# A top-2 mixture of experts routed batch by batch into fixed regions, on one core

## What was changed

Each expert owns a region of 2,048 slot rows, so a slot is the expert's region plus the running count of the batches so far, and needs no totals. Statistics, turn, score, pick, count and slots are done for a batch at a time: in the first feed-forward batches 0 to 2 inside the attention of the next batch, in the second batch 0 inside retention's last batch, then 1 and 2 together, then 3. Scatters follow each group. ScalarE multiplies the gate into the rows before the scatter, so a row carries only its home behind it, and the units read no gates. The shared expert runs on 512 tokens at once, from the transposed rows that the router uses, and not as units. The units read from a table where their tile begins. All slot rows (19,456 for each feed-forward, formerly 5,120) are cleared at the start. Loops in the attention's and retention's ScalarE, GpSimd and VectorE code, and in the result scatters, are unrolled.

```diff
-    RW = D + 3
+    RW = D + 1
+    CW = 4
+    REG = NT * P
+    ROWS = (E - 1) * REG + NS * P
+        GROUPS = [((0,), (1,), (2,), (3,)), ((0,), (1, 2), (3,))]
+        def route_pick_dve(f, q):
...
+            dve.wait_ge(S["sc_out"], rq)
+            for k in range(2):
+                ve.tensor_reduce(top[:, k, 0:n], sc[:, 0:n, :], AX.X, ALU.max)
...
+        def route_slots_dve(f, q):
...
+            ve.wait_ge(S["cnt_out"], rq)
+            ve.tensor_tensor(cnt[:, 0:n, :], cnt[:, 0:n, :],
+                             eoff[:, :].rearrange("p (t e) -> p t e", t=1).to_broadcast([P, n, E]), ALU.add)
...
+        def route_count_pe(pe, f, q, small):
...
+            te.matmul(small[:, 0:n * E], causal, either[:, 0:n, :].rearrange("p t e -> p (t e)"),
+                      start=True, stop=False)
...
+            for t in range(n - 1):
+                last = te.matmul(small[:, (t + 1) * E:n * E].rearrange("p (t e) -> p t e", e=E), ones[:, :],
+                                 either[:, t:t + 1, :].to_broadcast([P, n - 1 - t, E]), start=False,
+                                 stop=(t == n - 2))
...
+        def route_gates_act(act, f, q):
...
+                    for k in range(2):
+                        last = se.activation(rows_of[f][b][:, k, t, 0:D], plain_of[f][b][:, t, :], ACT.Copy,
+                                             scale=gts[:, k, i * TT + t:i * TT + t + 1])
...
+        def scatter_pool(pool, f, q, pairs):
+            if 0 in pairs:
+                pool.wait_ge(S["routed"], sum(len(GROUPS[e]) for e in range(f)) + q + 1)
+                pool.wait_ge(S["rows_gated"], sum(len(GROUPS[e]) for e in range(f)) + q + 1)
+                pool.wait_ge(zeroed[f], 16)
+            for i in pairs:
...
         def attn_pe(pe):
...
+                if b > 0 and g == 1:
+                    route_turn_pe(pe, 0, b - 1, TURN_A)
+                elif b > 0 and g == 2:
+                    route_score_pe(pe, 0, b - 1, TURN_A)
+                elif b > 0 and g == 3:
+                    route_count_pe(pe, 0, b - 1, TURN_A)
...
         def attn_act(act):
...
+                    elif at == 3 and b > 0 and g == 2:
+                        route_gates_act(act, 0, b - 1)
...
         def attn_pool(pool):
...
                 for g in range(HG):
                     mask(s, g)
+                    if b > 1 and at < 2:
+                        scatter_pool(pool, 0, b - 2, (at * HG + g,))
...
+        def shared_mid_pe(pe, f, b, c):
...
+            te.matmul(own[0][:, :], wff[:, U - 1, c * P:(c + 1) * P], turned_of[f][b], start=True, stop=True)
+            te.matmul(own[1][:, :], wff[:, U - 1, FF + c * P:FF + (c + 1) * P], turned_of[f][b],
+                      start=True, stop=True).then_inc(S["s_mids"], 1)
...
+        def meet_dve(f):
+            final = len(GROUPS[f]) - 1
+            if f == 0:
+                route_stats_dve(3)
+                route_deviations_dve()
+                route_normalise_dve(0, 3)
+                shared_hide_dve(0, 0, 0)
+                shared_hide_dve(0, 0, 1)
+            shared_hide_dve(f, 1, 0)
+            if f == 1:
+                route_slots_dve(1, 1)
+            else:
+                shared_add_dve(0, 0)
+            route_pick_dve(f, final)
+            shared_hide_dve(f, 1, 1)
+            shared_add_dve(f, 1)
+            shared_hide_dve(f, 2, 0)
+            route_slots_dve(f, final)
+            shared_hide_dve(f, 2, 1)
+            route_map_dve(f, SMALL)
+            shared_hide_dve(f, 3, 0)
+            shared_add_dve(f, 2)
+            shared_hide_dve(f, 3, 1)
+            shared_add_dve(f, 3)
+            ve.drain()
...
         def units_sp(sp, f):
...
+                    sp.load(held[k], rowbase[0:1, bass.ds(j, 1)])
+                    at = bass.RuntimeValue.of_register_unchecked(held[k], min_val=0, max_val=ROWS - P)
+                    sp.wait_ge(S["u_copied"], base + j + 1)
+                    sp.dma_start(xs[:, k, :], xg[f][bass.ds(at, P), :]).then_inc(loaded[k], 16)
...
         def retain_dve(dve):
...
                 for t in range(TT):
+                    if final and t == 2:
+                        route_pick_dve(1, 0)
+                    elif final and t == 3:
+                        route_slots_dve(1, 0)
...
             sp.wait_ge(S["zero_set"], 1)
             for f in range(2):
+                n, w = ROWS // (CW * P), CW * RW
+                sp.dma_start(xg[f].rearrange("(j p c) w -> p j (c w)", p=P, c=CW),
+                             bass.AP(blank[:, :, :].tensor, blank[:, :, :].offset,
+                                     [blank[:, :, :].ap[0], [0, n], [1, w]])).then_inc(zeroed[f], 16)
```

More of the change, by code:

```diff
@@ L88, in hybrid_block_kernel @@
         ones = sb("ones", [P, P])
-        zrow = sb("zrow", [P, D + 2])
-        homes = sb("homes", [P, 2 * NT + NS], I32)
-        home = sb("home", [P, NB], I32)
+        blank = sb("blank", [P, CW, RW])
+        homes = sb("homes", [P, NS], I32)
+        rowbase = sb("rowbase", [P, NS], I32)
+        eoff = sb("eoff", [P, E])
+        counts = sb("counts", [P, B + 1, E])
+        GT = 2 * TT
+        sc = sb("sc", [P, GT, E])
+        cnt = sb("cnt", [P, GT, E])
+        pick = sb("pick", [P, 2, GT, E])
+        either = sb("either", [P, GT, E])
+        tmpe = sb("tmpe", [P, GT, E])
+        best = sb("best", [P, GT])
+        top = sb("top", [P, 2, GT])
+        gts = sb("gts", [P, 2, GT])
+        slotf = sb("slotf", [P, 2, GT])
         st6 = sb("st6", [P, NT + 1, 6])
@@ L167, in hybrid_block_kernel @@
         stored_y = [sem(f"stored_y{k}") for k in range(4)]
+        zeroed = [sem(f"zeroed{f}") for f in range(2)]
         fetched = [sem(f"fetched{b}") for b in range(B)]
@@ new lines, in hybrid_block_kernel, with rows_view, plain_view @@
+        W3 = WR + WX + T
+        def rows_view(v):
+            return v.rearrange("p (k t w) -> p k t w", k=2, t=TT)
+        def plain_view(v):
+            return v.rearrange("p (t d) -> p t d", t=TT)
+        assert all((b + 1) * W3 <= (b + 1) * NG * TT * HG * VW for b in range(B))
+        assert B * (WR + WX) + (B - 1) * T <= STEPS * TT * P
+        rows_of = [[rows_view(big[:, b * W3:b * W3 + WR]) for b in range(B)],
+                   [rows_view(late_room[:, b * WR:(b + 1) * WR]) for b in range(B)]]
@@ new lines, in route_pick_dve, with each @@
+        def route_pick_dve(f, q):
+            g = GROUPS[f][q]
+            n = len(g) * TT
+            rq = sum(len(GROUPS[e]) for e in range(f)) + q + 1
+            def each(v):
+                return v.rearrange("p (t e) -> p t e", e=1).to_broadcast([P, n, E])
+            dve = ve
+            dve.wait_ge(S["sc_out"], rq)
+            for k in range(2):
+                ve.tensor_reduce(top[:, k, 0:n], sc[:, 0:n, :], AX.X, ALU.max)
+                ve.drain()
+                ve.tensor_tensor(tmpe[:, 0:n, :], sc[:, 0:n, :], each(top[:, k, 0:n]), ALU.is_equal)
+                ve.drain()
+                ve.tensor_tensor(tmpe[:, 0:n, :], tmpe[:, 0:n, :],
+                                 order.rearrange("p (t e) -> p t e", t=1).to_broadcast([P, n, E]), ALU.mult)
+                ve.drain()
+                ve.tensor_reduce(best[:, 0:n], tmpe[:, 0:n, :], AX.X, ALU.max)
+                ve.drain()
+                ve.tensor_tensor(pick[:, k, 0:n, :], tmpe[:, 0:n, :], each(best[:, 0:n]), ALU.is_equal)
+                ve.drain()
+                if k == 0:
+                    ve.scalar_tensor_tensor(sc[:, 0:n, :], pick[:, 0, 0:n, :], LOW, sc[:, 0:n, :],
+                                            ALU.mult, ALU.add)
+                    ve.drain()
+            ve.tensor_tensor(either[:, 0:n, :], pick[:, 0, 0:n, :], pick[:, 1, 0:n, :], ALU.add)\
+                .then_inc(S["picked"], 1)
+            ve.drain()
+            before, upto = counts[:, g[0], :], counts[:, g[-1] + 1, :]
+            ve.tensor_reduce(upto, either[:, 0:n, :].rearrange("p t e -> p e t"), AX.X, ALU.add)
+            ve.drain()
+            last = ve.tensor_tensor(upto, upto, before, ALU.add)
+            if g[-1] == B - 1:
+                last.then_inc(S["totalled"], 1)
+            ve.drain()
@@ new lines, in route_slots_dve @@
+        def route_slots_dve(f, q):
+            g = GROUPS[f][q]
+            n = len(g) * TT
+            rq = sum(len(GROUPS[e]) for e in range(f)) + q + 1
+            at = g[0] * TT
+            ve.wait_ge(S["cnt_out"], rq)
+            ve.tensor_tensor(cnt[:, 0:n, :], cnt[:, 0:n, :],
+                             eoff[:, :].rearrange("p (t e) -> p t e", t=1).to_broadcast([P, n, E]), ALU.add)
+            ve.drain()
+            for k in range(2):
+                ve.tensor_tensor(pick[:, k, 0:n, :], pick[:, k, 0:n, :], cnt[:, 0:n, :], ALU.mult)
+            ve.drain()
+            for k in range(2):
+                ve.tensor_reduce(slotf[:, k, 0:n], pick[:, k, 0:n, :], AX.X, ALU.add)
+            ve.drain()
```

(274 more changed lines are left out.)

501 lines of the change are left out of this document (179 added, 322 removed).

## The computation

```python
scores_aE = x_aD @ router_DE                        # 2048 tokens, 8 experts
topv_aK, topi_aK = jax.lax.top_k(scores_aE, 2)
masked_aE = full(-inf).at[arange(a)[:, None], topi_aK].set(topv_aK)
gates_Ea = sigmoid(masked_aE).T                     # 0 for an expert that is not picked
routed_in_EaD = x_aD[None] * gates_Ea[:, :, None]
mid_EaF = einsum('ead,edf->eaf', routed_in_EaD, w_in_eDF)       # F = 256
sw_EaF = einsum('ead,edf->eaf', routed_in_EaD, w_swiglu_eDF)
out_EaD = einsum('eaf,efd->ead', silu(mid_EaF) * sw_EaF, w_out_eFD)
shared_aF = silu(x_aD @ w_in_shared_FD.T) * (x_aD @ w_swiglu_FD.T)
out_aD = shared_aF @ w_out_shared_DF.T + out_EaD.sum(0)
x = x + attn_a(layernorm(x)); x = x + ffn(layernorm(x))
x = x + attn_b(layernorm(x)); x = x + ffn(layernorm(x))
```

## The kernel as it stood

| | |
|---|---|
| Time, median of 3 | 799.62 us (797.45 to 802.77) |
| Profiled execution, its time and its span | 802.05 us, 800.3 us |
| Busy: PE, DVE, ACT, POOL | 605.2, 469.2, 276.5, 336.6 us |
| 363.5 to 408.2 us: PE, DVE, POOL busy | 30.57, 22.58, 30.85 us |
| 408.2 to 482 us: PE, DVE, POOL busy | 73.10, 49.59, 33.38 us |
| 500 to 636 us: PE, DVE, ACT busy, granted clock | 90.72, 84.47, 36.93 us, 0.74 |
| 657.8 to 702.3 us: PE, DVE, POOL busy | 30.86, 22.50, 30.66 us |

### Its profile

One profiled execution on the slowest core, in us unless ns is written; L12 is line 12 of the kernel. 1 busy time (PEld: TensorE's weight loads), 2 busy tenths in 40 slices (PEclk: granted clock), 3 DMA queues, 4 the chain that ended last, 5 costly groups with the idle time before them and its releaser, 6 DMA issues.

```text
span 800.3 us, 14877 instructions
## 1 busy us (share of the span) xinstructions
PE 605.2 (76%) x3758; PEld 358.1 (45%) x3759; DVE 469.2 (59%) x1557; ACT 276.5 (35%) x721; POOL 336.6 (42%) x534
## 2 busy tenths in 40 slices
PE   3665439999999999946869993668667439599990
PEld 2232114555555555543535662335345435355660
DVE  7888852435546445455636663555667656356662
ACT  1654312444444444222324552334321113235550
POOL 5455424555555555406724554112111007624451
PEclk9988656999999999966969997689876558889996
DMA  8996000000000000002222224000000003122216
GB/s 301 168 118 18 0 0 1 1 1 2 1 1 1 1 2 1 1 0 78 71 54 70 70 63 129 0 2 2 1 1 2 0 10 101 52 61 66 70 56 171
DMA packets 55744, 34.96 MB, mean 44 GB/s; under 512 B 15249, under 2 KB 52753, under 8 KB 55441
## 3 DMA queue, kind: packets, MB, share of 16 engines
q1 hardware_dynamic: 51088, 24.82, 15.8%
q0 software_dynamic: 4608, 9.54, 3.8%
HBM read 16.25 MB, written 15.95 MB: 40 GB/s over the span
## 4 chain that ended last, share of the span: by engine, by line
PE 53%; DVE 22%; POOL 8%; issue 8%; DVEq 3%; DMA 3%; SPq 1%; ACT 1%; POOLq 0%; ACTq 0%
PE bank L574 10%; PE bank L984 10%; POOL slot_rows L895 7%; PE bank L588 7%; PE bank L563 5%; PE bank L598 4%; PE bank L998 4%; PE bank L1326 2%; PE bank L991 2%; PE bank L979 2%; DVE nt L194 1%; DVE nt L192 1%; PE bank L1310 1%; DMA qks<-results 1%; PE bank L1364 1%
## 5 line engine op out<-in xcount | busy, mean ns | idle before, releaser
L639 ACT ACTIVATE probs<-bank 128x512 f32<-128x512 f32 (+1 forms) x192 | 87.1, 526 | 145.8 <-PE bank L563 143.3
L984 PE MATMUL bank<-wff,big 128*128 (+1 forms) x224 | 130.1, 665 | 0.2
L906 POOL DMA_INDIRECT results<-big,home x80 | 76.6, 957 | 95.7 <-DVE home L1089 87.9
L659 POOL TENSOR_SCALAR_AFFINE_SELECT probs<-probs 128x128 f32<-128x128 f32 (+1 forms) x192 | 59.1, 330 | 97.1 <-ACT probs L639 96.8
L574 PE MATMUL bank<-probs,big 128*64 128x256 f32 (+3 forms) x512 | 86.2, 460 | 1.0 <-POOL probs L659 1.0
L1038 ACT ACTIVATE big<-bank,big 128x256 f32<-128x256 f32 x80 | 38.0, 475 | 98.6 <-PE bank L984 98.6
L998 PE MATMUL bank<-wfo,big 128*128 (+1 forms) x448 | 69.4, 277 | 2.6 <-ACT big L1049 1.6
L664 POOL TENSOR_TENSOR first_two<-probs 128x384 f32<-128x384 f32 x64 | 63.9, 999 | 10.5 <-issue 10.5
L1068 DVE COPY big<-big 128x2 f32<-128x2 f32 x112 | 22.8, 204 | 71.4 <-PE bank L979 71.1
L979 PE MATMUL bank<-cst,big 128*128 128x128 f32 x112 | 34.3, 306 | 38.8 <-DMA big<-slot_rows 20.5
L1281 POOL TENSOR_SCALAR_AFFINE_SELECT big<-big 128x512 f32<-128x512 f32 x32 | 19.7, 639 | 98.0 <-ACT big L1418 98.0
(11 more groups left out here) (220 smaller groups left out, 1106.0 us busy)
## 6 DMA issues: line engine op xcount, KB each, us to landing
big<-slot_rows SPq DMA_DIRECT2D x80, 65.5 KB
slot_rows<-zrow SPq DMA_DIRECT2D x2, 2600.0 KB, 31.3
qks<-results SPq DMA_DIRECT2D x16, 256.0 KB, 4.9
wff<-in_ffn_in SPq DMA_DIRECT2D x1, 2304.0 KB, 12.9
results<-big,home POOLq DMA_INDIRECT x80, 2.2
wfo<-in_ffn_out SPq DMA_DIRECT2D x1, 1152.0 KB, 12.6
big<-big SPq DMA_DIRECT2D x16, 65.5 KB
big<-qks SPq DMA_DIRECT2D x16, 65.5 KB
```

The costliest lines, as they stand in the source:

```text
L639: se.activation(probs[:, g, 512 * c:512 * c + WIDTH[c]], SB[c][:, 0:WIDTH[c]], ACT.Exp).then_inc(S["expd"], 1)
L659: last = ge.affine_select(out=blk, in_=blk, compare_op=ALU.is_ge, fill=0.0, base=0, pattern=[[0, n], [1, P]] if n > 1 else [[1, P]], chann ...
L906: nc.gpsimd.indirect_dma_start(yg[f][:, :], bass.IndirectOffsetOnAxis(home[:, k:k + 1], 0), ys[:, k, :], None).then_inc(stored_y[k], 16)
L984: te.matmul(MID[k][:, :], xT[:, k, :], wff[:, w, :], start=True, stop=True)\
```

## Forecast, written ahead of the run

Two stretches before the routed units were to decide, with attention and units bound by TensorE. Gains of 25 and 13 us (38), less 18 given back (9 and 3 in attention, 6 in retention), is 20: 780 us, range 758 to 800.

## On the chip

New time over old: 1.027, so slower.

The changed kernel takes 822.75 us (median of 4, 819.17 to 824.62) where the kernel before took 801.19 beside it: the ratio is 1.027 (95% interval 1.0212 to 1.0329). It is slower by 2.7%; forecast were 780 us and a gain.

The account below looks back on a forecast made before the run.

Parts of the forecast that it names:

- waits on copies and gates in the attention: In the attention, waits on copies and gates for the early routing were to add about 3 us in all.
- 9 us for the routing's own matmuls in the attention: Four turns, four scores and the counts lengthen the TensorE-saturated attention by about 3 us a batch, 9 in all.
- 25 us gained between the attention and the first routed unit: First feed-forward, 67 us before: 22 + 8 x 1.22 + 5 is 37 us, perhaps stretched to about 42.
- 13 us gained in the second feed-forward: From retention's last add to the first routed unit: 17 + 24 x 1.22 + 6, about 53 us.
- 6 us lost in retention: In retention, VectorE's pick and slots and TensorE's small matmuls for batch 0 add some 6 us.
- The longer clearing of the slot rows hides under the attention; units are as before: Clearing more slot rows ends under the attention, and the units stay bound by TensorE; no change in time forecast.
- The strongest way to the other side: In the attention, gates and scatters delay exps and masks, stalling TensorE 3 us in each of twelve steps: about 810 us.

## Looking back

### Why the prediction was wrong

**The main cause.** The changed kernel is slower because two pieces of routing stand too early in two engines' instruction order, inside an attention whose TensorE had almost no idle time (213.37 us busy of 215 before). ScalarE's gate block waits for VectorE's pick and works 2.9 us in front of the fourth head's exponentials. GpSimd's first scatter of a batch waits for slots that VectorE has not written, in front of the next head's mask. TensorE needs both the exponentials and the mask. With the gate block moved behind those exponentials the kernel took 800.39 us, with the scatters moved one attention step later 806.20, with both 785.32, against 822.75 as changed and 801.19 before. So the two positions cost 37.4 us, more than the 21.6 by which the change lost.

**How one wait costs 9 us.** The attention runs in steps, one for each head group of a batch, and each begins with a turn (the transposes of its queries and keys); a plain step, without gates or scatters, takes 13.48 us. The step with the gate block took 23.84 us, TensorE being idle for 3.59 of them and busy for 20.25; the mean granted clock of the step was 0.71. With the block moved, the same step took 14.45, all busy, at 1.00. So 3.59 us of the 9.39 are the idle time and 5.80 are the same matmuls at a lower clock: from 228.57 to 240.58 TensorE was busy without a break at 0.50, which is 1.2 GHz. In the step with the first scatter, 20.88 us against 13.48 with both pieces moved, it is 5.33 us idle and 2.07 slower of 7.40. Over the attention from 125 us to its last add, 266.33 us against 230.17 with both moved, busy time went from 240.79 to 223.86 and idle time from 25.5 to 6.3: 19.2 us of waiting and 16.9 of clock. (About 3 us of further difference lies in the first steps, which come up to the full clock sooner in some executions than in others, and favours the changed kernel.)

The Trainium skill, "TensorE: Matmul & The Clock Gate", section "Architectural detail: the array is 16× 32×32, not 1× 128×128", says "ACT/DVE are strict FIFO; GPSIMD is per-Q7 strict FIFO" (first in, first out). The trace agrees: GpSimd was idle for 9.34 us in front of the waiting scatter, though the exponentials for the mask behind it were done 7.8 us before that mask began.

**Steps of the prediction, one by one.**

- *"About 3 us" in all for waits on copies and gates in the attention.* This is the step that failed. The attention grew by 49.9 us where 12 were forecast. From 125 us to the last add TensorE was idle for 25.5 us, where it had been for 1.6 before, and 16.9 us more went to the slower clock behind the stalls; these two stand against the 3. A wait was priced as if other work could pass it, and as if TensorE went on at full clock behind it. VectorE does its pick after the normalising of the step before, and the slots likewise, so the pick comes 5.9 us behind the step's turn and the slots 2.9, of the 13.5 us of a plain step; ScalarE had come to its wait 1.84 us before the pick and GpSimd 9.34 before the slots. The order of the calls in the changed kernel, read beside the saturated TensorE of the trace, pointed to it.
- *9 us for the routing's own matmuls in the attention.* Right: with both pieces moved TensorE is busy for 223.86 us from 125 us to the last add, before for 214.51, so 9.35 more. The waits that are left there are 6.31 us against 1.63, so 4.7 where 3 were forecast.
- *25 us gained between the attention and the first routed unit, from 22 us of routing, eight scatters and 5 us of landing, with 5 us more for the shared expert and the map.* 18.7 measured, 23.6 with both pieces moved. Eight scatters did run at once, and the last eight began 32.1 us after the add, where 22 and 5 were summed; with both pieces moved it was 28.4. The missing part goes along with the clock: the same 122 matmuls of that gap take 36.09 us at 0.74 in the changed kernel and 29.18 at 0.85 with both moved. Why the clock was lower there is open: with the scatters alone moved, the attention's last gate step stands as it was, and yet the gap took 42.80 us at 0.90; with the gate block alone moved it took 45.81 at 0.82.
- *13 us gained in the second feed-forward.* 12.6 measured. The scatters start 19.1 us after the add, where 17 were summed, and all 24 follow one another 1.26 us apart, where 1.22 were.
- *6 us lost in retention.* 8.4 measured, 7.7 with both moved.
- *The longer clearing of the slot rows hides under the attention; units are as before.* No cost of the clearing shows: the DMA engines are at rest from about 80 us on, and the attention's first turn comes at 114.87 us where it came at 114.54. The stretch from the first routed units to the first result added moved by 1.2 us.
- *The strongest way to the other side: exps and masks delayed by gates and scatters, 3 us of stall in each of twelve steps, 810 us.* The mechanism was the right one, with the wrong spread and price: five steps, not twelve, and 7 to 10 us in each of the four that lie between two turns, not 3, since the clock was left out. The fifth, the attention's last step, cost some 4 (35.71 us from its turn to the last add, 31.46 with both pieces moved). It got a chance of 0.07.

What is left over: with both pieces moved, the kernel is at 785.32 us where 780 were forecast. The rest of the sum therefore holds to within 5 us, and the sign turned on two positions in the order of instructions. Part of that closeness is luck: in the profiled execution the attention, both gaps and retention come out 0.3 to 1.7 us worse than forecast, and the two stretches that begin at the routed units, forecast as unchanged, 2.5 and 3.5 better, which no run took apart.

### What to carry to other kernels

When work is put into a stage whose matmul engine is saturated, look up for each added wait when its producer finishes on the step's own clock, and what stands behind the wait in that engine's order: a wait that is already fulfilled stops nothing, one that is not stops all that follows. Place it behind the last piece that the matmul engine needs from that engine, or a step later: here two such moves, with no work taken away, were worth 37.4 us. Price a stall of a busy TensorE by the rows after it too, since 3.59 us of waiting here cost 9.4, and 3.79 us in another step some 4.

### What the runs showed of the hardware that was not expected

After 3.59 us of idling, TensorE's granted clock was 0.50 for the whole of the next 12.0 us (228.57 to 240.58), though it was busy in all of that time; at 241.69 the eight transposes of a turn took 0.61 us again, as in plain steps. Nor does the length of a stall tell how long the slow clock lasts. The five longest stalls of the changed kernel's attention, in order of time, were 3.59, 4.70, 3.56, 4.40 and 3.79 us, and these are the stretches right behind them, at or near the lower of the two levels, 1.2 GHz (us, then PE, weight loads, DVE, ACT, POOL busy with instructions, granted clock, DMA share, GB/s):

```profile
228.57:240.58 12.01, 12.01 (x49) 5.82 (x49) 0.00 (x0) 2.92 (x7) 2.93 (x5) 0.50 0.01 1
247.00:250.19 3.19, 3.19 (x9) 0.77 (x9) 0.00 (x0) 0.00 (x0) 1.98 (x2) 0.50 0.00 0
303.06:315.49 12.43, 12.43 (x51) 6.25 (x51) 0.00 (x0) 2.92 (x7) 2.93 (x5) 0.50 0.00 0
321.70:331.90 10.20, 10.20 (x41) 4.04 (x41) 0.69 (x1) 2.72 (x6) 6.32 (x11) 0.50 0.05 15
380.53:383.50 2.97, 2.97 (x9) 0.69 (x9) 0.00 (x0) 0.00 (x0) 0.99 (x1) 0.54 0.00 0
```

What sets the difference between 3 and 12 us is open. The price goes with it: two stalls of nearly the same length, 3.59 and 3.79 us, cost their steps 9.4 us and some 4.

GpSimd's scatters between the masks are not free even when their slots are long there: with both pieces moved, the steps with three or four of them (15.79, 15.44 and 15.31 us between turns) are 1.0 to 1.7 us longer than steps with the same routing matmuls and no scatter (14.05 and 14.44). TensorE is idle for 1.61, 0.84 and 1.13 us in them, which is most of the 4.7 us by which waiting in the attention still exceeds the kernel before. This rests on comparing steps; no run left the scatters out.
